# Sorting a graph layer's edges: a counting sort with ranks and scatters, and a bitonic network in its place

**Profiler page.** The page is one execution under the profiler, slowest core; times in us unless marked ns, Lnnn a source line. Parts: engine busy times, 40 slices in busy tenths (PEclk is TensorE's granted clock), DMA queues, the critical chain, the costliest instruction groups (busy, mean ns, idle before and its releaser), DMA issues. The chain is left out here.

```text
span 5542.9 us, 51701 instructions
## 1 busy us (share of the span) xinstructions
PE 2281.1 (41%) x10126; PEld 1543.5 (28%) x10126; DVE 3245.0 (59%) x9708; ACT 1789.6 (32%) x3673; POOL 3513.4 (63%) x2896
## 2 busy tenths in 40 slices
PE   1765541333333333333333337204466666655000
PEld 1445421222222222222222224104244344433000
DVE  4776896777777777777777779463222222222127
ACT  0110111444454445444444456103222222222000
POOL 0005002888888888888888887563677777777760
PEclk9995675555555555555555556555788888887555
DMA  3222103434444444444444444212222222222144
GB/s 108 87 84 101 40 31 108 150 129 134 139 135 130 140 128 135 138 134 131 138 130 133 141 134 129 81 34 70 62 36 44 36 38 36 41 40 37 16 132 153
DMA packets 274448, 532.48 MB, mean 96 GB/s; under 512 B 82023, under 2 KB 186051, under 8 KB 266588
## 3 DMA queue, kind: packets, MB, share of 16 engines
q1 hardware_dynamic: 161952, 401.41, 20.6%
q0 software_dynamic: 105952, 123.06, 10.9%
q10 hardware_dynamic: 6364, 6.40, 0.3%
HBM read 341.46 MB, written 196.25 MB: 97 GB/s over the span
## 5 line engine op out<-in xcount | busy, mean ns | idle before, releaser
L1224 POOL DMA_INDIRECT stage_got<-gnn_rows,stage_idx x784 | 1255.8, 1602 | 241.6 <-issue 238.4
L1224 POOL DMA_INDIRECT stage_got<-ffn_rows,stage_idx x1024 | 1043.4, 1019 | 368.8 <-issue 324.8
L1081 POOL DMA_INDIRECT sorted_src<-stage_away_src,stage_away_at x768 | 852.8, 1110 | 237.8 <-issue 234.0
L1028 PE MATMUL stage_free<-stage_oh_hi,stage_oh_lo 128*128 128x64 bf16 x1024 | 237.2, 232 | 1571.8 <-ACT stage_sort_small L1037 1263.7
L1290 ACT ACTIVATE stage_rows<-stage_y 128x320 f32<-128x320 f32 (+1 forms) x120 | 439.8, 3665 | 496.4 <-DVE stage_y L1282 496.4
L1651 PE MATMUL stage_ph<-ffn_xt_all,stage_w 128*128 (+1 forms) x896 | 409.1, 616 | 443.6 <-ACT stage_hid L1684 414.6
L1028 PEld LDWEIGHTS stage_free<-stage_oh_hi,stage_oh_lo 128*128 128x128 bf16 x1024 | 106.7, 104 | 1692.4 <-ACT stage_sort_small L1037 1320.3
L1031 PE MATMUL stage_at<-stage_sort_small 128*128 128x64 f32 x2048 | 566.6, 426 | 0.0
L1282 DVE TENSOR_TENSOR_SCAN stage_y<-stage_chunk_parts,stage_y 128x340 f32<-128x340 f32 (+1 forms) x120 | 520.3, 4336 | 0.0
L1031 PEld LDWEIGHTS stage_at<-stage_sort_small 128*128 128x128 f32 x2048 | 519.9, 313 | 1.0 <-issue 1.0
L1272 DVE TENSOR_TENSOR stage_y<-stage_got,stage_chunk_parts 128x64 f32<-128x64 f32 (+1 forms) x480 | 434.3, 966 | 14.6 <-ACT stage_chunk_parts L1261 14.4
(11 more groups left out here) (448 smaller groups left out, 5099.3 us busy)
## 6 DMA issues: line engine op xcount, KB each, us to landing
state_gnn<-stage_rows SPq DMA_DIRECT2D x56, 1848.0 KB, 7.0
stage_row_d<-in_L_ffn_edge_index_dram SPq DMA_DIRECT2D x128, 512.0 KB, 4.5
stage_row_lo<-dst_lo SPq DMA_DIRECT2D x128, 512.0 KB, 5.5
y<-stage_yrow SPq DMA_DIRECT2D x28, 896.0 KB
tail_fin_y<-y SPq DMA_DIRECT2D x7, 3584.0 KB, 20.4
qkv<-project_kmax_parts SPq DMA_DIRECT2D x49, 384.0 KB
stage_got<-ffn_rows,stage_idx POOLq DMA_INDIRECT x1024, 2.5
mix_mix_parts<-qkv SPq DMA_DIRECT2D x7, 1792.0 KB, 7.4
```

Source lines behind the costliest of these rows:

```text
L1028: pe.matmul(free[:, 0:HIS], oh_lo[:, s, j, :], oh_hi[:, s, j, :], start=False, stop=False, skip_group_check=True).then_inc(table_next, 1)
L1081: pool.indirect_dma_start(out=self.sorted_dram[:, :], out_offset=bass.IndirectOffsetOnAxis(ap=away_at[:, s, j:j + 1], axis=0), in_=away_sr ...
L1224: pool.indirect_dma_start(out=got[:, s, t, :], out_offset=None, in_=self.row_dram[g.name][:, :], in_offset=bass.IndirectOffsetOnAxis(ap=id ...
```

**Old kernel.**

| | before |
|---|---|
| time, median of 3 runs | 5,548.6 us (5,547.24 to 5,548.85) |
| the profiled execution, its time / its span | 5,544.6 / 5,542.9 us |
| GpSimd (POOL) busy | 3,513.4 us, 63% |
| VectorE (DVE) busy | 3,245.0 us, 59% |
| TensorE (PE) busy | 2,281.1 us, 41% |
| ScalarE (ACT) busy | 1,789.6 us, 32% |

**Task.**

```python
# layer 1: edges (src, dst), sorted by dst
x = x + gnn(xn, src, dst, W, att) + mix(xn, ...)
# FFN: edge_index = (2, 131072) random sources and targets below 8192, used on 6250 rows
h     = (x_flat @ W_gat).reshape(M, 4, 4)
e     = leaky_relu(a_src[src] + a_dst[dst], 0.2)
ee    = exp(e - segment_max(e, dst)[dst])
alpha = ee / segment_sum(ee, dst)[dst]
agg   = segment_sum(h[src] * alpha[:, :, None], dst)
# scores of agg choose 2 of 4 experts; out += g * (gelu(x @ W1 + b1) @ W2 + b2)
```

**Patch.**

`sort_columns`, `sort_parts` (ranks, one-hot placing, scatters) and the scratch tensors they use are gone. `sort_edges` takes their place, before the first layer's chunks: target and source are packed in one 32-bit word, which is compared as a float, and a bitonic network sorts the 131,072 words. A partition's row holds 1,024 keys. Distances within a row are compared in place; for distances across partitions the keys are transposed by TensorE in 128 x 128 blocks, copied back by ScalarE, compared, and transposed again. Descending halves are made by flipping signs. `gnn_and_sort` becomes `gnn_edges`, the chunk loop alone.

```diff
-    def sort_columns(self, stack):
-    def sort_parts(self, stack):
...
+    def sort_edges(self):
...
+            def row_stride(bit):
+                return 4 << bit if bit < ROW_BITS - 2 else 1 << (bit - (ROW_BITS - 2))
...
             @block.tensor
             def _(pe):
+                for n in range(turns):
+                    for h in range(2):
+                        pe.wait_ge(ready, n * 2 + h + 1)
+                        for j in range(HALF // P):
+                            mm = pe.transpose(tp[:, h, j * P:(j + 1) * P], keys[at[n]][:, h * HALF + j * P:h * HALF + (j + 1) * P],
+                                              ident[:, :])
+                        mm.then_inc(turned, 1)
+            @block.scalar
+            def _(act):
+                for n in range(turns):
+                    for h in range(2):
+                        act.wait_ge(turned, n * 2 + h + 1)
+                        act.activation(keys[1 - at[n]][:, half(h)], tp[:, h, :], ACT.Copy).then_inc(back, 1)
...
+                def compare(now, cols, stride):
+                    small, large = two(keys[now][:, cols], stride)
+                    low, high = two(keys[1 - now][:, cols], stride)
+                    dve.tensor_tensor(low, small, large, ALU.min)
+                    return dve.tensor_tensor(high, small, large, ALU.max)
...
+                for k in range(1, ROW_BITS + 1):
...
+                    for bit in range(k - 1, -1, -1):
+                        if k == ROW_BITS and bit == 0:
+                            break
+                        compare(now, slice(0, W), row_stride(bit))
+                        dve.drain()
+                        now = 1 - now
+                for k in range(ROW_BITS + 1, top + 1):
+                    for h in range(2):
+                        compare(now, half(h), row_stride(0))
+                        dve.drain()
+                        part = keys[1 - now][:, half(h)]
+                        dve.tensor_scalar(part, part, turn[:, k - ROW_BITS - 1:k - ROW_BITS], None, ALU.mult).then_inc(ready, 1)
...
+                    bits_here = range(k - ROW_BITS - 1, -1, -1)
+                    for bit in bits_here:
+                        if bit == bits_here[0] or bit == 0:
+                            for h in range(2):
+                                if bit == bits_here[0]:
+                                    dve.wait_ge(back, (n - 1) * 2 + h + 1)
+                                ins = compare(now, half(h), 1 << bit)
+                                if bit == 0:
+                                    ins.then_inc(ready, 1)
+                        else:
+                            compare(now, slice(0, W), 1 << bit)
+                        dve.drain()
+                        now = 1 - now
...
+                    for bit in range(ROW_BITS - 1, -1, -1):
+                        if bit == ROW_BITS - 1:
+                            for h in range(2):
+                                dve.wait_ge(back, (n - 1) * 2 + h + 1)
+                                compare(now, half(h), row_stride(bit))
+                        elif bit > 0 or k == top:
+                            compare(now, slice(0, W), row_stride(bit))
+                        else:
+                            break
+                        dve.drain()
+                        now = 1 - now
...
-    def gnn_and_sort(self, fin, finm):
+    def gnn_edges(self, fin, finm):
...
             @block.gpsimd
             def _(pool):
-                for s in range(2):
-                    edge.pool_gather(pool, bound, s, s)
-                sort.pool_scatter(pool, places, 0, 0)
-                edge.pool_gather(pool, bound, 2, 0)
-                with pool.Fori(1, both) as i:
-                    for s in range(2):
-                        k = i * 2 + (s - 1)
-                        edge.pool_gather(pool, bound, i * 2 + (s + 1), 1 - s)
-                        sort.pool_scatter(pool, places, k * 2 - 1, 1)
-                        sort.pool_scatter(pool, places, k * 2, 0)
...
+                bound = pool.to_reg(NPAD - 1)
+                in_pairs(pool, GNN.chunks, lambda c, i, s: edge.pool_gather(pool, bound, c, s))
...
             def _(dve):
                 edge.dve_start(dve)
...
+                def step(c, i, s):
+                    edge.dve_logits(dve, c, i, s)
+                    edge.dve_weigh(dve, c, s)
+                    edge.dve_scan(dve, c, s)
+                in_pairs(dve, GNN.chunks, step)
                 edge.dve_end(dve)
...
-                self.sort_columns(mine)
+                self.sort_edges()
                 begin("starts_gnn")
                 self.starts(GNN, mine)
...
-                begin("iotas")
-                self.gnn_and_sort(fin, finm)
+                begin("stage1")
+                self.gnn_edges(fin, finm)
```

More of the change, by code:

```diff
@@ L55 @@
 FFN = Graph("ffn", 131072, 1024, 16, 16, 0.2)
-SORT_BLOCKS = P
-SORT_TILES = FFN.width // P
-PUT_TILES = 2
+ROW_BITS, PART_BITS = 10, 7
+assert FFN.width == 1 << ROW_BITS and P == 1 << PART_BITS
+DST_MAX, KEY_DST, KEY_SRC, KEY_BIAS = (1 << 13) - 1, 17, 4, 1 << 11
 def first(i):
@@ L156, in setup @@
         self.carry_at = {g.name: self.sb(keep, f"carry_at_{g.name}", [P, NT + 7], I32) for g in (GNN, FFN)}
-        self.base_ffn = self.sb(keep, "base_ffn", [P, HIS])
         self.counts = {g.name: self.sb(keep, f"counts_{g.name}", [P, HIS]) for g in (GNN, FFN)}
@@ L165, in setup @@
         self.carry_dram = {g.name: self.dram(f"carry_{g.name}", [P, g.state]) for g in (GNN, FFN)}
-        self.lo_dram = self.dram("dst_lo", [P, FFN.width], I32)
-        self.sorted_dram = self.dram("sorted_src", [P * FFN.width, 1], I32)
         self.kmax = self.sb(keep, "kmax", [P, D])
@@ L238, in counting_parts @@
         hist = self.ps(stack, "hist", [P, 512])
-        names = ("padded", "dst_loaded", "iota_made", "hot", "counted", "lo_ready", "lo_stored")
-        padded, loaded, iota_made, hot, counted, lo_ready, lo_stored = (self.sem(stack, n) for n in names)
+        names = ("padded", "dst_loaded", "iota_made", "hot", "counted")
+        padded, loaded, iota_made, hot, counted = (self.sem(stack, n) for n in names)
         class Steps:
@@ L256, in sp_load, with sp_end @@
                     sp.dma_start(dst_i[:, :], dst.rearrange("(p w) -> p w", w=W)).then_inc(loaded, 16)
-            def sp_end(sp, store_lo):
+            def sp_end(sp):
                 sp.wait_ge(loaded, 16 * loads)
[L260 to L263, removed]
             def pool_iota(pool):
@@ L287, in dve_split @@
                 dve.drain()
-                dve.tensor_scalar(part_i[:, :], dst_i[:, :], P - 1, None, ALU.bitwise_and).then_inc(lo_ready, 1)
+                dve.tensor_scalar(part_i[:, :], dst_i[:, :], P - 1, None, ALU.bitwise_and)
                 dve.drain()
@@ L346, in _ @@
                 dve.drain()
-                if g is FFN:
-                    dve.tensor_copy(self.base_ffn[:, :], run[:, :])
                 dve.tensor_copy(base[:, :], run[:, 0:NT])
@@ L491, in _ @@
                 in_pairs(sp, NT, store)
-                count.sp_end(sp, False)
+                count.sp_end(sp)
                 for s in range(2):
@@ L695, in _ @@
                 in_pairs(sp, groups, load_q)
-                count.sp_end(sp, True)
+                count.sp_end(sp)
                 def store_x(g, i, s):
@@ L880, in _ @@
                 count.dve_take(dve)
-    def sort_columns(self, stack):
+    def sort_edges(self):
         nc, io = self.nc, self.io
-        W, T = FFN.width, SORT_TILES
+        W, HALF = FFN.width, FFN.width // 2
         ident = self.ident
         dst, src = io["L0_ffn_edge_index"][1, :], io["L0_ffn_edge_index"][0, :]
[L889 to L892, removed]
+        top = ROW_BITS + PART_BITS
@@ L893, in sort_columns @@
         with ExitStack() as here:
[L894 to L898, removed]
-            block = here.enter_context(nc.Block())
+            raw_dst, raw_src = self.sb(here, "raw_dst", [P, W], I32), self.sb(here, "raw_src", [P, W], I32)
@@ new lines, in sort_edges @@
+            keys = [self.sb(here, f"keys{j}", [P, W]) for j in range(2)]
+            place, bits = self.sb(here, "place", [P, 1], I32), self.sb(here, "bits", [P, PART_BITS + 1], I32)
+            odd, turn = self.sb(here, "odd", [P, 2]), self.sb(here, "turn", [P, PART_BITS])
+            tp = self.ps(here, "tp", [P, 2, HALF])
+            placed, loaded, ready, turned, back = (self.sem(here, n) for n in ("placed", "loaded", "ready", "turned", "back"))
+            block = here.enter_context(nc.Block())
@@ new lines, in sort_edges, with half, turned_buffers @@
+            turns = 2 * (top - ROW_BITS)
+            def row_stride(bit):
+                return 4 << bit if bit < ROW_BITS - 2 else 1 << (bit - (ROW_BITS - 2))
+            def half(h):
+                return slice(h * HALF, (h + 1) * HALF)
+            def turned_buffers():
+                now, out = (ROW_BITS * (ROW_BITS + 1) // 2) % 2, []
```

(232 more changed lines are left out.)

139 lines of the change are left out of this document (removed).

**Predicted.** GpSimd's gathers and scatters were taken to bound the 2,592 us stretch. 5,548.6 - 2,592 + 1,532 (gathers, last chunk) - 27 (old preparation, tables, clearing) + 305 (sort) gave about 4,767 us, range 4,710 to 4,840.

**After the run.** The kernel now needs 14.2% less time.

The changed kernel takes 4,759.37 us (median of 8 runs, 4,756.46 to 4,761.17) against 5,548.73 us (8 runs), a ratio of 0.8576 with a 95% interval of 0.8567 to 0.8586. The profiled execution has a span of 4,752.8 us, 790.1 us less than before.

A forecast was written before the change was run, and what follows sets the result against it.

The forecast's parts named there:

- What bounded the kernel: First graph layer beside the sort: GpSimd's 784 gathers and 768 scatters, together 2,588 us, fill the stretch of 2,592 us.
- The gathers stay as they are: Stretch after the scatters go: gathers keep their mean of 1,602 ns, so it falls to their 1,497 us.
- The work of the last chunk comes into the open: End of the stretch: last chunk's scan, copy and store, once behind trailing scatters, add about 35 us, making 1,532.
- The price of the network: New sort: 153 stages, each a minimum and maximum of 512 keys a partition, taken as 220 us.
- a contiguous and a strided price: Network's stages: 188 us at 1,226 ns for 1,024 elements, 306 us at the strided product's 1,753 ns for 896.
- The turns: New sort: 14 turns through TensorE and ScalarE, each with about 3 us of exposed wait.
- loads, keys and sign flips: New sort, besides stages and turns: 45 us allowed within its total of about 305 us.
- The way to slower: Small-stride compares and drains at five times the contiguous price: network over 1,100 us, kernel about 5,580 us; slower, chance 0.02.

**Why the prediction was right.**

The forecast was 4,767 us, and 4,759.4 was measured. The mechanism was right: GpSimd's transfers set the length of the stretch. That the total came out within 8 us is luck: the gathers were put 44 us too low and the sort 48 us too high, and the two errors cancel.

*What bounded the kernel.* The forecast took GpSimd's list of indirect transfers, 784 gathers and 768 scatters, for the limit of the 2,592 us in which the first graph layer and the sort ran side by side. That is the main cause of the result, and it was shown from both sides. With 768 scatters put back alone into the changed kernel it took 5,716.0 us, 957 more than the 4,759.4 of the changed kernel. With the scatters taken out alone, the kernel before took 5,102.5 us, 445 less than before, and the stretch fell from 2,592 to 2,160 us. VectorE was busy for 89% of what was left, with the counting sort's one-hots and ranks beside the chunks: it was the next limit, and only because the change drops that work too does the stretch fall by another 585 us, to 1,576. The sort in its place takes 235 us of this back (257 us standing alone, where the old preparation took 22).

*The gathers stay as they are: the step that failed.* The forecast knew that VectorE's chunk work delays some gathers, and let their mean of 1,602 ns stay because that work stays: 1,497 us with their gaps. They took 1,541.8 us (1,289.9 busy at a mean of 1,645 ns, and gaps of 251.9). The mean is no property of a gather. It is 1.0 us plus a delay that VectorE's scan and products impose on whatever GpSimd is issuing, so it depends on which transfer stands where when the scan runs. Before, the 56 scans held up 54 gathers, of 7.84 us on average, and 2 scatters; after, 55 gathers, of 8.30 us on average (counted on the timelines), as the one held up now starts earlier in the scan: at the median 0.8 us behind its start, where it was 1.3. That is 33 of the 44 us. With scatters put back where the scan runs, the gathers' mean fell to 1,002 ns and the scatters' was 1,645. With the scan cut to 15 elements, no gather took more than 2.6 us. The gaps account for another 10 us: six of them, 222 us apart, last 2.3 to 3.3 us instead of 0.3, and what ends them the profile doesn't show.

*The work of the last chunk comes into the open.* The forecast put 35 us for the last chunk's scan, copy and store, which trailing scatters had hidden; 33.8 were measured between the last gather and the next stage.

*The price of the network.* Forecast 305 us for the whole sort, measured 256.7. The 153 stages were put at 220 us, between a contiguous and a strided price, as the small strides were expected to cost more. They took about 215: 126 whole stages of 1.37 us are 172, and the 27 that go in two halves, at about 1.6 us each, the rest. The size was right and the reason was not. Compares of keys 1, 2, 256 and 512 elements apart all took 0.69 us for 512 pairs. A stage is two instructions and the drain behind them, 1.37 us, where the contiguous price, that of one instruction of 1,024 elements, was 1.23, and the stages in halves cost more again; that makes the difference to 188 us. The Trainium skill, page "SBUF — State Buffer", section "Door 1: The DMA port swizzle", says that SBUF is read in lines of 16 bytes, and that consecutive accesses that hit a line at least twice have full bandwidth. Every view of the network touches two floats or more of a line, and its compares run at the contiguous price; the product of the gathered rows, which steps 1,040 bytes from element to element, took 1,754 ns for 896. No run here gave a compare a view that touches each line once, so that the line is the reason is not shown.

*The turns.* The forecast put 14 turns of the keys through TensorE and ScalarE at 3 us of exposed wait each, 42 us; measured are 15.6 us of waits for ScalarE, 1.1 us a turn. While one half of the keys is turned, VectorE works on the other half, which hides most of a turn. Here lies half of the surplus of 48 us. The rest is mostly loads, keys and sign flips: 45 us were allowed, and from the load to the first compare it took 11.6 us (868.56 to 880.13), the flips some 13.

*The way to slower.* The forecast let the kernel end slower if the compares at small strides ran at five times the contiguous price, and put the network then at over 1,100 us and the kernel at about 5,580. That sum does not hold: five times 1,226 ns over all 153 stages is 938 us, and with the forecast's 42 us for turns and 45 for loads and flips the kernel would have taken about 5,490 us, still less than before. The condition didn't arise either, as no stride cost more than a contiguous run.

**What to carry to other kernels.**

Find the engine whose list of work fills a stretch without a gap, and take a change's worth from what it takes off that list; then look which engine comes next, since that caps the gain (here the stretch fell by 432 us with the scatters alone gone, and by 1,017 with the VectorE work behind them gone too). A sort that is all wide, regular instructions can stand alone on the path at 257 us and still beat one that runs beside other work, when that one uses the engine that sets the time. A group's mean under contention is no price: look at the single instructions on the timeline, separate the undisturbed ones (1.0 us) from the held-up ones (8.2 us), and ask on whom the delay will fall once the neighbours are gone.

**What the runs showed of the hardware that was not expected.**

VectorE's scan holds up GpSimd's indirect transfers almost for its whole length: in the changed kernel one transfer takes 8.2 to 8.3 us instead of 1.0 in 55 of 56 scans, and cutting the scan to 15 elements gave back 405 us of the kernel's time, as GpSimd is the limit there, where the 56 scans themselves are 463 us of VectorE's. Float products with both inputs in SBUF held the transfers up as well, from 1.0 to between 1.3 and 2.3 us each. Left undisturbed, an indirect transfer of 128 rows costs GpSimd about 1.0 us and a gap of 0.30, for gathered rows of 1,040 bytes as for scattered words of 4.
